# The last two FFN passes through diagonal matrices on TensorE, and the last stage's weights loaded in pieces from two queues

### Which function is being tuned?

```python
def _L0_attn_ref(x, A, Bm, Cm, Dm, ln_w, ln_b, W_out, b_out):
    def step(h, x_t):                        # 8192 tokens, D = 512, a state of 16 per channel
        h = jnp.einsum('dnm,bdm->bdn', A, h) + Bm[None] * x_t[..., None]
        return (h, jnp.einsum('dn,bdn->bd', Cm, h) + Dm * x_t)
    ...
    y = gelu(layernorm(y, ln_w, ln_b))
    return x + y @ W_out.T + b_out
def _L0_ffn_ref(x, Win, bin_, W1, b1, W2, b2, Wout, bout):   # M = 64, INNER = 16
    s = jnp.einsum('btd,dm->btm', x, Win) + bin_
    h = jax.nn.relu(s[..., None] * W1 + b1)
    g = jnp.einsum('btmh,mh->btm', h, W2) + b2
    return jnp.einsum('btm,md->btd', g, Wout) + bout
mod = (_silu(c) @ wmod)                      # sa, ca, ga, sb, cb, gb
h = _layernorm(x) * (1 + ca) + sa
x = x + ga * _L0_attn_ref(h, ...)
h = _layernorm(x) * (1 + cb) + sb
x = x + gb * _L0_ffn_ref(h, ...)
```

### What does the change do?

Weights of the last stage: the columns (W1, b1, W2, b2, bin) are loaded ahead of the second half's tap store, Win ahead of its first tap load; bo, bout, W_out (in four pieces of 128 rows, into another place) and Wout go to ScalarE's queue, each with a wait of its own. The products with the gates, the transposes of W_out, and the fold of the constants into b1 and Win stand at other groups. FFN: in the last two passes (14 and 15) VectorE copies s to SBUF and makes 7 of the terms as max(s*W1, -b1), ScalarE makes 9 as relu. TensorE adds terms 0 to 11 in PSUM, through diagonal matrices with W2 on the diagonal, which GpSimd makes during units 10 to 25; VectorE sums terms 12 to 15 in SBUF, with the constants that the maxima left out, and adds the two sums. The order on all engines after the last unit is written out anew, and output unit 29 gets PSUM banks of its own.

```diff
-                    if g == 20:
-                        sp.wait_ge(S["o_mm"], 2 * (NG - HG // 2))
-                        sp.dma_start(WoN, Wo_in.rearrange("(o p) d -> p o d", p=P)).then_inc(S["ld_wo"], 16)
-                    if g == 4:
-                        sp.dma_start(WinS[:, :, :], Win_in.rearrange("(q p) m -> p q m", p=P)).then_inc(S["ld_w"], 16)
-                    if g in (5, 6):
-                        rows = slice(64 * (g - 5), 64 * (g - 4))
+                    for a in (0, 64):
+                        rows = slice(a, a + 64)
                         for dst, src in ((W1c, W1_in), (b1c, b1_in), (W2c, W2_in)):
                             sp.dma_start(dst[rows, :], src).then_inc(S["ld_w"], 16)
...
             for half in range(HALVES):
+                if half:
+                    load_ffn_columns()
...
                 sp.wait_ge(S["u_mm"], 8 * (half + 1))
+                if half:
+                    sp.wait_ge(S["yb_mm"], HALVES)
+                    sp.dma_start(WinS[:, :, :], Win_in.rearrange("(q p) m -> p q m", p=P)).then_inc(S["ld_w"], 16)
...
-                    if half == HALVES - 1:
-                        load_last_weights(g)
...
@@ gpsimd
+                    if half == HALVES - 1 and g == 11:
+                        gp.wait_ge(S["ld_b"], 32)
+                        chain(gp.tensor_tensor(b1row, b1row, SA, ALU.add))
                     if half == HALVES - 1 and g == 13:
-                        gp.wait_ge(S["ld_w"], 16 * 15)
-                        chain(gp.tensor_tensor(b1row, b1row, SA, ALU.add))
-                    if half == HALVES - 1 and g == 14:
                         gp.tensor_tensor(b1row, b1row, GA, ALU.mult).then_inc(S["rows_r"], 1)
...
+                if CB + 2 <= u < CB + 2 + INNER:
+                    h = u - CB - 2
+                    gp.tensor_scalar(diag[:, h, :], ident[:, :], W2c[:, h:h + 1], None, ALU.mult).then_inc(S["diag_r"], 1)
@@ scalar
+            act.wait_ge(S["lvl_mm"], HALVES * HSTEPS)
+            act.dma_start(b1row, bo_in.partition_broadcast(P)).then_inc(S["ld_b"], 16)
+            act.dma_start(b2row, bout_in.partition_broadcast(P)).then_inc(S["ld_b"], 16)
+            for o in range(QB):
+                act.wait_ge(S["t_mm"], HG + 3 * o + 2)
+                act.dma_start(WoN[:, o, :], Wo_in[o * P:(o + 1) * P, :]).then_inc(S["ld_wo"], 16)
+            act.wait_ge(S["y_ev"], HG + 14)
+            for a in (0, 64):
+                act.dma_start(WoutN[a:a + 64, :], Wout_in).then_inc(S["ld_wout"], 16)
...
+            tail_relus(TP0, T_A)
+            x2_columns(NU - 2)
+            xhat2(NU - 1)
+            tail_relus(TP0, T_E)
+            x2_columns(NU - 1)
+            tail_relus(TP0 + 1, T_A)
+            tail_relus(TP0 + 1, T_E)
@@ vector
+            def tail_inputs(p):
+                dve.wait_ge(S["s_mm"], FP * (p + 1))
...
+                dve.tensor_copy(sS[:, p % 2, :], PS[:, 5 if p == TP0 else 3, 0:FP * P]).then_inc(S["sc_r"], 1)
+            def tail_maxes(p, hs):
+                for h in hs:
+                    dve.tensor_scalar(rt[p % 2][:, h, :], sS[:, p % 2, :], W1c[:, h:h + 1], tcol[:, h:h + 1], ALU.mult,
+                                      ALU.max).then_inc(S["tail_d"], 1)
...
+                if u == NU - 1:
+                    tail_inputs(TP0)
+                    tail_maxes(TP0, T_D[:4])
+                first_residual(u, 1)
+            tail_maxes(TP0, T_D[4:])
+            second_residual(NU - 6)
+            tail_sum(TP0)
+            tail_gates(TP0)
+            tail_inputs(TP0 + 1)
+            tail_maxes(TP0 + 1, T_D)
+            second_residual(NU - 5)
+            tail_sum(TP0 + 1)
+            second_residual(NU - 4)
+            tail_gates(TP0 + 1)
+            for u in range(NU - 3, NU):
+                second_residual(u)
@@ tensor
-                    if half == HALVES - 1 and 24 <= g < 24 + QB:
-                        q = g - 24
+                    if half == HALVES - 1 and 20 <= g < 20 + QB:
+                        q = g - 20
...
-                    if half == HALVES - 1 and g == 18:
+                    if half == HALVES - 1 and g == 28:
...
+                    mm = pe.matmul(PS[:, 4 + p - TP0, 0:FP * P], diag[:, h, :], rt[p % 2][:, h, :], start=(k == 0),
+                                   stop=(k == len(T_ORDER) - 1))
...
+            t_x(NU - 2, 0)
+            t_x(NU - 2, 1)
+            tail_products(TP0, range(0, 8))
+            out2(NU - 6, True)
+            s_prod(NU - 2)
+            t_x(NU - 1, 0)
+            t_x(NU - 1, 1)
+            tail_products(TP0, range(8, 12))
+            s_prod(NU - 1)
+            out2(NU - 5, True)
+            tail_products(TP0 + 1, range(0, 6))
+            out2(NU - 4, True)
+            tail_products(TP0 + 1, range(6, 12))
+            for u in range(NU - 3, NU):
+                out2(u, True)
```

More of the change, by code:

```diff
@@ L46 @@
 BR = 32
+TP0 = NU // FP - 2
+T_D, T_A, T_E = range(0, 7), range(7, 12), range(12, 16)
+T_ORDER = (0, 1, 7, 2, 8, 3, 4, 9, 5, 10, 6, 11)
 RELU_RING = 4
@@ L167, in adaln_ssm_kernel @@
         xr += [flat_block(0)[:, 1024 * i:1024 * (i + 1)].rearrange("p (t d) -> p t d", t=TPU) for i in range(4)]
-        WoN = A0[:, 4608:6656].rearrange("p (o d) -> p o d", o=QB)
+        WoN = C0[:, 2048:4096].rearrange("p (o d) -> p o d", o=QB)
         WoT = C0[:, 2048:4096].rearrange("p (q d) -> p q d", q=QB)
+        diag = flat_block(1)[:, 0:INNER * P].rearrange("p (h m) -> p h m", h=INNER)
+        tcol = flat_block(1)[:, INNER * P:INNER * P + 32]
+        sS = flat_block(1)[:, 2560:2560 + 2 * FP * P].rearrange("p (r t) -> p r t", r=2)
+        gacc = flat_block(1)[:, 3072:3072 + 2 * FP * P].rearrange("p (r t) -> p r t", r=2)
+        rt = [flat_block(2 + r).rearrange("p (h t) -> p h t", h=INNER) for r in range(2)]
         Grow = CA1
@@ L200, in adaln_ssm_kernel, with out_bank @@
         PS = ctx.enter_context(nc.psum_tensor("PS", [P, 8, 512], f32))
+        def out_bank(u):
+            return {NU - 3: 0, NU - 1: 2}.get(u, 6)
         def pv_ps(r):
@@ L469, in _ @@
                         gp.wait_ge(S["rows_r"], 2)
-                    if half == HALVES - 1 and g == 16:
+                    if half == HALVES - 1 and g == 19:
+                        gp.tensor_tensor(Grow, CA1, GA, ALU.mult).then_inc(S["rows_r"], 1)
+                    if half == HALVES - 1 and g == 21:
+                        gp.wait_ge(S["ld_wout"], 32)
                         gp.tensor_tensor(WoutS, WoutN, GB, ALU.mult).then_inc(S["rows_r"], 1)
-                    if half == HALVES - 1 and g == 17:
-                        gp.tensor_tensor(Grow, CA1, GA, ALU.mult).then_inc(S["rows_r"], 1)
                         gp.wait_ge(S["rows_r"], 4)
@@ L507, in _ @@
                     residual(u + 2)
+                if u == CB + 1:
+                    gp.wait_ge(S["yh_r"], 2 * CB)
+                    gp.tensor_scalar(tcol[:, 0:len(T_D)], b1c[:, 0:len(T_D)], -1.0, None, ALU.mult)
+                    chain(gp.tensor_tensor(tcol[:, 8:8 + len(T_D)], W2c[:, 0:len(T_D)], b1c[:, 0:len(T_D)], ALU.mult))
+                    for h in T_D:
+                        a, b = (b2c if h == 0 else tcol[:, 15 + h:16 + h]), tcol[:, 8 + h:9 + h]
+                        chain(gp.tensor_tensor(tcol[:, 16 + h:17 + h], a, b, ALU.add))
+                if CB + 2 <= u < CB + 2 + INNER:
+                    h = u - CB - 2
+                    gp.tensor_scalar(diag[:, h, :], ident[:, :], W2c[:, h:h + 1], None, ALU.mult).then_inc(S["diag_r"], 1)
         @block.scalar
@@ L606, in _ @@
                         act.wait_ge(S["split_r"], 1 + i)
-                    if k == 0 and i == 1:
-                        act.wait_ge(S["y_ev"], HG + 8)
                     act.activation(part[i], row, ACT.Copy).then_inc(S["part_r"], 1)
-            act.activation(warm[:, :], half_neg[:, 0:1], ACT.Gelu).then_inc(S["warm_r"], 1)
+            act.activation(warm[:, :], half_neg[:, 0:1], ACT.Gelu)
             def yhat(u):
@@ L662, in _, with tail_relus @@
             gelu(0, 1)
-            for u in range(NU + LAG):
+            def tail_relus(p, hs):
+                act.wait_ge(S["sc_r"], p - TP0 + 1)
+                for h in hs:
+                    act.activation(rt[p % 2][:, h, :], sS[:, p % 2, :], ACT.Relu, scale=W1c[:, h:h + 1],
+                                   bias=b1c[:, h:h + 1]).then_inc(S["tail_a"], 1)
+            for u in range(NU):
                 w = u - 1
                 hs = H_A if w % 2 else H_B
-                m = 5 if u < NU else 2
-                if 3 <= w <= NU + 2:
-                    relus((w - 3) // 2, hs[:min(m, 3)])
+                if w >= 3:
+                    relus((w - 3) // 2, hs[:3])
                 if u + 1 < NU:
                     yhat(u + 1)
-                if 3 <= w <= NU + 2:
-                    relus((w - 3) // 2, hs[min(m, 3):m])
-                if 1 <= w <= NU:
+                if w >= 3:
+                    relus((w - 3) // 2, hs[3:5])
+                if w >= 1:
```

(90 more changed lines are left out.)

38 lines of the change are left out of this document (13 added, 25 removed).

### What did one profiled run look like?

How to read it: one execution, slowest core, us unless ns; L and a number is a source line. 1 busy time by engine, 2 the same in 40 slices (tenths; PEclk the granted TensorE clock), 3 DMA queues, 4 the chain that set the end, 5 groups by cost and what they waited for, 6 DMA issues and landing times. The chain is left out here.

```text
span 815.9 us, 24628 instructions
## 1 busy us (share of the span) xinstructions
PE 730.7 (90%) x10031; PEld 498.5 (61%) x10031; DVE 540.0 (66%) x1198; ACT 439.6 (54%) x957; POOL 470.1 (58%) x657
## 2 busy tenths in 40 slices
PE   5769878889999988887869999999999999999974
PEld 4757767866799977765644555555555555555541
DVE  7847867733543368533454478888888888887766
ACT  1647875100012471100114698888888888888863
POOL 5645644732445517515239888877787777787500
PEclk9989999998999999987889999999999999999985
DMA  8858300278800001277961201322222332221113
GB/s 230 298 206 311 119 16 4 63 153 203 208 17 4 4 16 44 64 176 167 205 197 55 104 1 52 104 103 83 100 78 104 104 103 80 96 84 53 52 60 122
DMA packets 111903, 86.54 MB, mean 106 GB/s; under 512 B 49840, under 2 KB 83248, under 8 KB 111792
## 3 DMA queue, kind: packets, MB, share of 16 engines
q1 hardware_dynamic: 111792, 84.99, 35.2%
HBM read 67.67 MB, written 17.30 MB: 104 GB/s over the span
## 5 line engine op out<-in xcount | busy, mean ns | idle before, releaser
L1197 PE MATMUL PS<-arenaC,arenaA 128*128 128x512 f32 x512 | 241.4, 604 | 0.0
L395 POOL TENSOR_TENSOR arenaC<-arenaA,par 128x512 f32<-128x512 f32 x104 | 107.3, 1039 | 83.6 <-ACT arenaA L599 42.2
L1065 PE MATMUL PS<-arenaA,arenaC 64*64 64x80 f32 x1792 | 124.3, 240 | 21.6 <-DVE arenaC L764 16.8
L1197 PEld LDWEIGHTS PS<-arenaC,arenaA 128*128 128x128 f32 x512 | 89.9, 191 | 87.3 <-issue 82.8
L655 ACT ACTIVATE arenaA<-PS,ffc 128x256 f32<-128x256 f32 x256 | 128.6, 577 | 17.0 <-PE PS L1244 14.4
L963 DVE SCALAR_TENSOR_TENSOR PS<-arenaA,ffc,PS 128x256 f32<-128x256 f32 x224 | 108.9, 486 | 26.7 <-ACT arenaA L655 8.3
L1068 PE MATMUL PS<-arenaA,arenaC 64*64 64x64 f32 x1792 | 121.3, 224 | 0.4 <-issue 0.4
L1065 PEld LDWEIGHTS PS<-arenaA,arenaC 64*64 64x64 f32 x1792 | 96.6, 142 | 29.0 <-DVE arenaC L764 19.3
L776 DVE TENSOR_TENSOR XY<-PS,arenaA 128x256 f32<-128x256 f32 x128 | 48.4, 420 | 84.0 <-PE PS L1171 84.0
L1068 PEld LDWEIGHTS PS<-arenaA,arenaC 64*64 64x64 f32 x1792 | 100.9, 140 | 0.0
L764 DVE STREAM_TRANSPOSE arenaC<-arenaC 128x512 f32<-128x512 f32 x104 | 72.6, 703 | 42.1 <-POOL arenaC L395 38.2
(11 more groups left out here) (182 smaller groups left out, 1173.0 us busy)
## 6 DMA issues: line engine op xcount, KB each, us to landing
arenaC<-kernel_taps SPq DMA_DIRECT2D x64, 256.0 KB, 4.0
XY<-in_L_attn_x SPq DMA_DIRECT2D x38, 256.0 KB, 5.6
arenaC<-kernel_taps SPq DMA_DIRECT2D x64, 128.0 KB, 4.0
arenaC<-in_L_attn_x SPq DMA_DIRECT2D x15, 512.0 KB, 3.6
out<-arenaC SPq DMA_DIRECT2D x15, 512.0 KB, 2.7
arenaC<-in_L_attn_x SPq DMA_DIRECT2D x26, 256.0 KB, 4.5
XY<-in_L_wmod SPq DMA_DIRECT2D x6, 1024.0 KB, 8.4
XY<-in_L_attn_x SPq DMA_DIRECT2D x11, 512.0 KB, 3.7
```

Of the source, the lines that this page charges most:

```text
L395: gp.tensor_tensor(BDs[:, step % BDR, :, :].rearrange("p g (a m) -> p g a m", m=NS), src, msk, ALU.mult).then_inc(S["bdp_r"], 1)
L1065: pe.matmul(pv_ps(r)[e:e + BW, j, 0:LW + NS], BDTs[e:e + BW, b, j, :], PV[e:e + BW, g, PW - LW:PW + NS], start=True, stop=True)
L1197: mm = pe.matmul(PS[:, 2 + t, :], zT[:, u % 2, q, t * P:(t + 1) * P], WoT[:, q, :], start=False, stop=(q == QB - 1))
```

### How long did it take before?

| | |
|---|---|
| median of 2 runs | 812.01 us (807.43 and 816.59) |
| profiled execution, its own time | 817.91 us |
| its span | 815.9 us |
| busy in the span: PE / VectorE / ScalarE / GpSimd | 730.7 / 540.0 / 439.6 / 470.1 us |
| VectorE step of the FFN sum (L963, 128x256) | x224, mean 486 ns |
| ScalarE relu term (L655, 128x256) | x256, mean 577 ns |

### What happened to the run time?

Faster: a run takes 2.8% less time than it did.

The changed kernel takes 788.49 us (median of 11 runs, 785.70 to 792.54) against 811.85 us before (10 runs): ratio 0.9717, 95% interval 0.9683 to 0.9751, that is 23.4 us or 2.8% faster. Each ratio in this document is estimated from the fast runs of both kernels and can differ from the quotient of the medians by up to 0.4%. The changed kernel's profiled execution took 792.13 us, with a span of 790.4 us.

A forecast was written before the change was run, and what follows sets the result against it. The sync queue was taken to pace the second half's tap groups, TensorE the gapless stretch from about 440 to 775 us, and dependent VectorE steps the end; 812 - 12 - 8 = 792 us, range 780 to 805.

The forecast's parts named there:

- The tail: After the last unit: two passes of 16 dependent VectorE steps before the last stores get shorter, 8 us saved.
- the tap term: Second half's tap stage: 12 us of an excess of 21 us over the first half's pace are recovered.
- The unit loop: From about 440 to 775 us: TensorE busy without a gap, only small GpSimd products added, so the time stays.
- The excess of 21 us: Second half's tap stage: 2.68 us a group against 1.88 in the first half, 26 x 0.80 = 21 us.
- The ten column loads: Sync queue, second half's tap stage: ten loads of about 0.65 us each between tap loads, removed by the change.
- GpSimd's wait for Wout: Second half's tap stage: a 10.90 us wait in front of the products that feed TensorE, removed by the change.
- The single load of W_out: Second half's tap stage: the one large load, named as a removed part of the excess, without its own size.
- the chain of 16 dependent VectorE steps: Last two FFN passes: it stands in front of the last stores, 4.62 us for 8 steps, 9.2 us a pass.
- The 4.69 us: After the last unit, before the change: TensorE waits this long for VectorE.
- the second pass would cost about 5 us behind its input: Last FFN pass: with ScalarE's 9 relus of 0.5 us each it costs about 5 us instead of 9.
- TensorE's products at half clock: After the last unit: the products run at half clock and give back some of the gain, no size stated.
- The rival: Tail and tap stage: low clock, delayed output products, byte-bound taps; tail grows some 6 us to 818 us; slower 0.03.

### Why was the prediction right, and where it was off?

The main cause of the measured 23.4 us (811.85 to 788.49, ratio 0.9717, interval 0.9683 to 0.9751) is in the second half's tap stage, where TensorE multiplies Toeplitz blocks of taps that the sync queue loads in groups of 8 channels into a ring of four buffers. From the load of group 4 to that of group 31 it takes 53.6 us instead of 69.6. Ten small column loads no longer stand between tap loads on the sync queue, and GpSimd no longer waits for Wout in front of TensorE's operands; put back one at a time, these two cost 9 to 11 of the 16 us. The second cause is the tail behind the last unit, 31.5 us instead of 39.6, in which the last two FFN passes no longer run as 16 dependent steps of VectorE each: TensorE adds 12 of the 16 terms. With the loads changed alone the kernel took 796.69 us (ratio 0.9849), with the passes changed alone 804.54 us (0.9912), 14.5 and 6.6 us less than the median of before in the same series; each had its own stretch as in the changed kernel and the other one about as before.

**The sum and its two places.** 12 us were forecast for the tap stage and 8 us for the tail, 792 us in all. The tail gave 8.1 us. The tap stage gave 16.0 us in these two profiles; over all with the new loads unaltered it took 53.6, 52.5 and 51.9 us, and with the old ones 69.6 and 68.2, which is 16.2 us between the means. So the tap term was sized too small by 4 us. The unit loop between them was forecast to keep its time and did (363.8 and 364.6 us).

**The excess of 21 us.** It was worked out from 26 groups of 2.68 us, with the load at 342.85 taken as group 5. It was group 4, the one in front of Win's load: 27 groups of 2.58 us against 1.88 in the first half, an excess of 18.9 us. The change recovered 16 of them, at 53.6 / 27 = 1.98 us a group, nearly the first half's pace.

**The parts of the tap term.** The prediction named three. *The ten column loads*, about 0.65 us of issue each: with them alone put back the stage took 59.2 us, 5.6 more than the changed kernel and 6.5 more than 52.7, the mean of the three with the new loads unaltered, so this part was right in kind and size. *GpSimd's wait for Wout*: with it alone put back the stage took 57.0 us, 3.4 more than the changed kernel and 4.3 more than the mean; the gap between two groups went from 1.9 to 5.9 us. Of GpSimd's wait of 9.1 us in that run only these 4 us reached the groups; by the program GpSimd works up to four groups ahead, which would take up the rest. *The single load of W_out*: this step was wrong. Put back alone, with its late transposes, it left the stage at 53.9 us, which the variation between profiles covers. The Trainium skill ("Trainium Kernel Development and Optimization", Key Constraints) says that DMAs of the sync and scalar queues run on the same 16 engines, and that issuing from several engines "only saves the sequencer's issue time". The trace agrees: W_out's 1 MB in four pieces from ScalarE's queue and in one load from the sync queue gave the stage 53.6 and 53.9 us.

**What the prediction left out of this term.** The three put back one at a time give 6.5 + 4.3 + 1.2 = 12.0 of 16.2 us by the means, and 5.6 + 3.4 + 0.3 = 9.3 of 16.0 by the changed kernel alone. The other 4 to 7 us show only where the stalls stand together. Part of them is TensorE's clock, a term that the prediction did not have here. The granted clock in the stage of before is 0.78, 0.50 and 0.81 in three of five parts, behind the stalls, and 1.00 everywhere after; between groups 24 and 31 TensorE was busy 16.9 of 18.0 us at 0.81 and 13.5 of 13.8 us at 1.00, and 15.5 of 16.7 us at 0.90 in the kernel with the new passes alone. With W_out put back alone, whose transposes stand among these groups as they did before, TensorE was busy 14.0 of 15.2 us at 1.00. So about 1.4 us of its 4.2 belong to the later transposes and the whole load, and the other 1.5 to 2.8 go with the clock. About 1.3 us more are a row product that stood behind the Wout wait. What is left beyond that, between nothing and 4 us depending on the kernel compared with, has no cause shown. No run held the clock in this stage, and none put just these three parts back together, so this division is read from the traces and not shown by an experiment.

**The tail.** Named was the chain of 16 dependent VectorE steps a pass, 9.2 us. The old passes, once their relus came, were bound by VectorE: from 785.57, in the first, to the end of the second at 807.23 VectorE worked without a gap of over 0.2 us, on the chains and, between them, on the residual additions of four units. That it is not the clock was shown with extra products that held TensorE at 1.00 over the old passes: the second ended 31.3 us behind the last s product of the loop (the product with Win), against 31.0 without them and 23.2 with the new passes. The new passes also come with a new order on all engines, and no run has that order with the old chain. Its share is open; in the old first pass VectorE waited 2.66 us for a relu, which an order alone might have removed. The 4.69 us that the prediction read as a wait of TensorE are idle time of its weight loads in front of an output product; its products waited 3.12 us there.

That 8 us came out is in part luck. It was forecast that the second pass would cost about 5 us behind its input and that TensorE's products at half clock would give some back. Neither came out so. From the copy of s to the end of the second pass are 8.8 us: 0.4 for the copy, 9 relus of ScalarE to 778.30, but TensorE puts an output product between the two halves of its diagonal products and then needs 2.86 us for the second half (6 products, 12 records), and VectorE waits 1.12 us for them. And TensorE did not run at half clock: with the diagonal products in its gaps it stayed at 1.00, and a unit's output product (four records) took 1.13 us, where four of the last six had taken 2.08. The two errors cancel in part. The end of the first pass came 5.6 us earlier (13.9 us behind the last s product of the loop instead of 19.5), the distance between the passes shrank by 2.2 us more (9.3 instead of 11.5), and the rest behind them by 0.3 us (8.3 instead of 8.7).

The new passes copy s to SBUF before they use it. A page of the Trainium skill ("VectorE: DVE Perf Modes", Rules for kernel authors) says to accept the slower mode on PSUM or to copy "PSUM→SBUF first if you'll do many ops". The trace agrees: the copy took 0.42 us, then 7 maxima from SBUF 2.35 us, 0.34 us each. The first step of a sum, which reads one tensor, took 0.41 us in SBUF and 0.55 us with its result in PSUM. A step that reads two tensors gains less: 1.52 / 3 = 0.51 us in the new sum and 4.63 / 8 = 0.58 us in the old chain.

**The rival.** The way to slower was that TensorE's products would stand in front of the output products at the lower clock, and that the bytes would bind the tap stage. The clock was 1.00 in the tail until the last pass was done, and the tap stage moved 202 to 239 GB/s in its first parts where it had moved 139 and 213, so the bytes had not bound it.

### What carries over to other kernels?

Where one queue feeds a ring buffer, count the issues between the ring's loads and not their bytes: ten loads of at most 4 KB cost about 6 us here, and a 1 MB load made no difference that shows, in one piece on that queue or in four on another. A wait for late data belongs behind the products that the critical engine needs, also on an engine that looks idle. A tail of dependent VectorE steps can be shared with a TensorE that waits there, until TensorE has no gap left; what it brings is read at the last output, not from the busy time of the steps.

### What did the runs show of the hardware?

Stalls cost twice in the tap stage: with them TensorE was granted 0.50 to 0.81 in three of its five parts (it has the levels 1.2 and 2.4 GHz), and its products there took longer, 3.68 us for 64 records of the Toeplitz product right behind the wait for GpSimd against 2.12 at full clock. A small load holds the sync queue as long as a large one: 0.60 us for a load of 4 KB or 0.2 KB, 0.64 us for one of 128 KB. A float32 product counts as two records here, so an extra product of 128x512 took 0.9 us at full clock and not the 0.45 between two records; with 26 such products put into the tail, whose result nobody reads, an output product that was ready started 5.5 us late.
